# Context block over 16 samples: each load waits for the store one chunk back instead of two

## The chip, the cores and the metric

The kernel runs on one core of a Trainium2 chip. The metric is the device time of the program in microseconds (us), lower is better; three runs of the kernel before are given. One further execution was recorded by the hardware profiler, and every row below is from it.

## The reference

The input x has shape (16, 256, 128, 128), float32: 16 samples, 256 channels, 16384 positions. Each sample gets an attention-weighted mean over its positions, which is mapped through a 256 x 256 matrix and added back to every position:

```python
xf = x.reshape(n, c, h * w)
logits = jnp.einsum('ncs,c->ns', xf, w1) + b1
attn = jax.nn.softmax(logits, axis=-1)
pooled = jnp.einsum('ncs,ns->nc', xf, attn)
ctx = jnp.einsum('oc,nc->no', w2, pooled) + b2
return x + ctx[:, :, None, None]
```

The sum that is added to a sample is known only when the whole sample has been read, so a sample must lie in SBUF until its last chunk has been pooled.

## The kernel before

A sample is cut into CHUNKS = 16 chunks of 1024 positions. A chunk is 128 partitions x 2 halves of the channels x 1024 float32, which the profile gives as 1024.0 KB. SBUF holds SLOTS = 24 of them in the ring `xs`: one whole sample and half of the next. There are 256 chunks in all.

For every chunk PE makes the logits (L208, eight 128x512 matmuls), VectorE (DVE) takes their minimum (L301), ScalarE (ACT) takes the exponentials (L250), and DVE multiplies chunk and exponentials and sums (L308). After the sixteenth chunk of a sample DVE, PE and ACT make `context` (L316 to L333, L219, L256). From then on ACT adds `context` to the chunks of that sample in place (L262), one chunk ahead of each exponential of the next sample, and a chunk that has been added to may be stored. For the last sample DVE adds one half (L340).

All loads of x and all stores are issued by SyncE, in one queue and in a written order. First come the loads of the 24 slots. Then `stores_and_loads` runs once for each sample; for each chunk k it waits until ACT has added (`chunk_added`), issues the store of k (L152), waits until an earlier store has landed (`chunk_stored`), and issues the load that refills the slot of that earlier store (L141). LAG says how many places back that earlier store is. The load of global chunk c - LAG + 24 thus stands directly behind the store of chunk c. A landed transfer raises its semaphore by DONE = 16; the profile counts 16 DMA engines. Nothing else in the kernel uses LAG, apart from where the first sample starts to load (`first=LAG`) and where the last ones stop (`end=`).

In the order lists below, "waits chunk_stored0" on a load is the wait for the store of chunk 0 of a sample, "chunk_loaded8" is the wait for the load that last used the same semaphore, and "chunk_added2" on a store is the wait for ACT's addition.

Of the kernel before, what the change touches and what calls it, by code (L numbers as in the profile page):

```python
# [20 lines left out]
def context_block_kernel(nc: bass.Bass, x: bass.AP, w1: bass.AP, b1: bass.AP, w2: bass.AP, b2: bass.AP,  # L21
# [15 lines left out]
    ROUND = 3  # L37
    WARM_UPS = 12
    DONE = 16
    LAG = 2  # L40
    TOTAL = SAMPLES * CHUNKS
    LAST = SAMPLES - 1
    assert (ROUND * CHUNKS) % SLOTS == 0 and (ROUND * CHUNKS) % LOGIT_BUFS == 0
# [5 lines left out]
    with ExitStack() as ctx:  # L49
# [80 lines left out]
        def _(sp):  # L130
# [7 lines left out]
            def load(n, r, k, loads_before):  # L138

                wait(sp, chunk_loaded[k], loads_before)  # L140
                sp.dma_start(xs[:, slot(r, k)],  # L141
                             x_v[:, bass.ds(n, 1), :, k * CHUNK:(k + 1) * CHUNK]).then_inc(chunk_loaded[k], DONE)

            def stores_and_loads(n, r, first=0, end=CHUNKS):

                for m in range(3):
                    work_out((n + m) * (C * H * W) * 4)
                dma_ends = [work_out((n + m) * DONE) for m in range(3)]
                added = work_out((n + 1) * HALVES)
                for k in range(CHUNKS):  # L150
                    sp.wait_ge(chunk_added[k], added)
                    sp.dma_start(out_v[:, bass.ds(n, 1), :, k * CHUNK:(k + 1) * CHUNK],  # L152
                                 xs[:, slot(r, k)]).then_inc(chunk_stored[k], DONE)
                    if first <= k < end:
                        m, q = divmod(k - LAG, CHUNKS)
                        sp.wait_ge(chunk_stored[q], dma_ends[m + 1])
                        up, q = divmod(k - LAG + SLOTS, CHUNKS)
                        load(n + up, (r + up) % ROUND, q, dma_ends[up])
# [7 lines left out]
            for c in range(1, SLOTS):  # L166
                if c == SLOTS - 1:
                    sp.wait_ge(w2_transposed, HALVES * HALVES)
                load(c // CHUNKS, c // CHUNKS, c % CHUNKS, c // CHUNKS * DONE)
            stores_and_loads(0, 0, first=LAG)  # L170
            with sp.Fori(0, LAST // ROUND - 1) as i:
                for j in range(ROUND):
                    stores_and_loads(i * ROUND + (1 + j), (1 + j) % ROUND)
            for n in range(LAST - ROUND + 1, SAMPLES):

                stores_and_loads(n, n % ROUND, end=min(CHUNKS, TOTAL - SLOTS + LAG - n * CHUNKS))
            for k in range(CHUNKS):
# [210 lines left out]
```

## Time and profile before

| | us |
|---|---|
| median of 3 runs | 1476.0 |
| lowest and highest of them | 1446.36, 1478.7 |
| span of the profiled execution | 1461.5 |
| PE busy in it | 1046.1 (72%) |
| DVE busy in it | 938.4 (64%) |
| ACT busy in it | 829.0 (57%) |

For the profiled execution the span is the only time that is given; it lies between the lowest and the highest of the three runs. The table says that no compute engine is busy all the time. The DMA side is read from its own views: the busy share of the 16 engines together with the GB/s that they moved, and the waits of SyncE's queue.

### The profile page before, as it was taken

The page shows a single profiled execution, that of the slowest core. Times are in us where ns is not written, and L with a number is a line of the kernel's source. Part 1 is how long each engine was busy: PE and PEld are TensorE (multiplying, and loading weights), DVE is VectorE, ACT ScalarE, POOL GpSimd, SP SyncE. Part 2 cuts the span into 40 slices and gives each one's busy share as a digit, 9 for nine tenths or more (in the row PEclk, how much of TensorE's full clock was granted, in tenths as well). Part 3 has the DMA queues.
Part 4 walks back from the last instruction along what each step waited for, and adds up shares of the span by engine and source line. Part 5 has one row for each costly group of instructions (what it writes and reads, how often), then busy time and mean ns, then how long its engine had stood idle before and what let it go on. Part 6 is the DMA issues. An engine that isn't in the chain of part 4 may idle for free.

```text
span 1461.5 us, 9724 instructions
## 1 busy us (share of the span) xinstructions
PE 1046.1 (72%) x2204; PEld 431.4 (30%) x2204; DVE 938.4 (64%) x1701; ACT 829.0 (57%) x1025; POOL 0.7 (0%) x6
## 2 busy tenths in 40 slices
PE   9897778787778767677676677766766677666640
PEld 4343323233323223222232232322323222222220
DVE  6987777776777666565666565666656556555570
ACT  2386757666666646554555465554655555545562
POOL 0000000000000000000000000000000000000000
PEclk9999999999999998998999899999898989999975
DMA  9889999999999999999999999999999999999989
GB/s 358 339 309 420 419 420 420 420 420 420 421 420 420 421 412 345 330 339 341 341 364 366 360 350 348 359 356 359 365 354 333 339 333 338 341 327 335 335 322 394
DMA packets 140551, 537.65 MB, mean 368 GB/s; under 512 B 8912, under 2 KB 9168, under 8 KB 140496
## 3 DMA queue, kind: packets, MB, share of 16 engines
q1 hardware_dynamic: 139952, 536.91, 98.6%
q14 instruction: 51, 0.42, 0.1%
q10 hardware_dynamic: 544, 0.26, 0.1%
q8 instruction: 4, 0.07, 0.0%
HBM read 268.70 MB, written 268.44 MB: 368 GB/s over the span
## 4 chain that ended last, share of the span: by engine, by line
DMA 87%; DVE 5%; SPq 3%; ACT 1%; issue 1%; PE 1%; ACTq 0%; DVEq 0%
DMA out_dram<-xs 85%; DVE products L308 3%; SPq L141 2%; DVE logits L301 2%; DMA xs<-in_x_dram 2%; ACT xs L262 1%; PE logits L208 1%; PE mapped L219 0%; SPq L152 0%; ACTq L49 0%; ACT weights L256 0%; DVE w2T L295 0%; DVE weighted L321 0%; SPq L164 0%; SPq L162 0%
## 5 line engine op out<-in xcount | busy, mean ns | idle before, releaser
L208 PE MATMUL logits<-xs,neg_w 128*128 128x512 f32 x2048 | 1019.9, 649 | 323.5 <-DMA xs<-in_x_dram 290.9
L208 PEld LDWEIGHTS logits<-xs,neg_w 128*128 128x128 f32 x2048 | 405.5, 206 | 924.9 <-issue 783.0
L301 DVE TENSOR_SCALAR_CACHE_REDUCE logits<-logits,neg_b 128x1024 f32<-128x1024 f32 x256 | 330.7, 1292 | 446.0 <-PE logits L208 446.0
L308 DVE SCALAR_TENSOR_TENSOR products<-xs,exps 128x1024 f32<-128x1024 f32 x512 | 604.9, 1221 | 9.1 <-issue 9.1
L250 ACT ACTIVATE exps<-logits,neg_max 128x1024 f32<-128x1024 f32 x256 | 284.7, 1112 | 501.3 <-DVE logits L301 501.3
L262 ACT ACTIVATE xs<-xs,context 128x1024 f32<-128x1024 f32 x496 | 538.9, 1137 | 37.7 <-DVE context L333 37.7
L219 PE MATMUL mapped<-pooled,w2T 128*128 128x1 f32 x128 | 22.6, 298 | 45.4 <-DVE weighted L321 45.4
L250 ACT ACTIVATION_READ_ACCUMULATOR exps<-logits,neg_max 128x1 f32 x256 | 49.3, 193 | 0.0
L308 DVE DVE_READ_ACCUMULATOR products<-xs,exps 128x1 f32 x512 | 42.4, 83 | 0.0
L256 ACT ACTIVATE weights<-neg_max,neg_top 128x16 f32<-128x16 f32 x16 | 4.9, 308 | 63.8 <-DVE neg_top L316 63.8
L219 PEld LDWEIGHTS mapped<-pooled,w2T 128*128 128x128 f32 x128 | 21.8, 257 | 58.1 <-issue 58.1
L301 DVE DVE_READ_ACCUMULATOR logits<-logits,neg_b 128x1 f32 x256 | 36.3, 142 | 0.0
L333 DVE SCALAR_TENSOR_TENSOR context<-mapped,inverse,b_cols 128x2 f32<-128x2 f32 x16 | 3.5, 219 | 22.6 <-PE mapped L219 22.6
L340 DVE TENSOR_SCALAR xs<-xs,context 128x1024 f32<-128x1024 f32 x16 | 10.7, 749 | 0.0
L321 DVE SCALAR_TENSOR_TENSOR weighted<-pools,weights 128x16 f32<-128x16 f32 x32 | 4.3, 172 | 7.4 <-ACT weights L256 7.4
L235 PE MATMUL mapped<-xs 128*128 128x128 f32 x24 | 4.9, 396 | 1.5 <-POOL xs L184 1.5
L235 PEld LDWEIGHTS mapped<-xs 128*128 128x128 f32 x24 | 4.7, 306 | 1.5 <-POOL xs L184 1.5
L329 DVE RECIPROCAL inverse<-total 128x1 f32<-128x1 f32 x16 | 2.6, 163 | 0.6
L325 DVE SCALAR_TENSOR_TENSOR weighted<-sums,weights 128x16 f32<-128x16 f32 x16 | 2.7, 170 | 0.0
L316 DVE TENSOR_REDUCE neg_top<-neg_max 128x1 f32<-128x16 f32 x16 | 2.6, 165 | 0.0
L321 DVE DVE_READ_ACCUMULATOR weighted<-pools,weights 128x1 f32 x32 | 2.6, 82 | 0.0
L250 ACT ACT_TABLE_LOAD x1 | 1.3, 1283 | 1.8 <-issue 1.8
(13 smaller groups left out, 4.9 us busy)
## 6 DMA issues: line engine op xcount, KB each, us to landing
out_dram<-xs SPq DMA_DIRECT2D x256, 1024.0 KB, 16.0
xs<-in_x_dram SPq DMA_DIRECT2D x255, 1024.0 KB, 14.5
xs<-in_x_dram SPq DMA_DIRECT2D x2, 512.0 KB, 6.2
xs<-in_L_conv_w_dram ACTq DMA_DIRECT2D x1, 256.0 KB, 3.3
w_cols<-in_L_conv_w_dram SPq DMA_DIRECT2D x1, 1.0 KB, 2.5
neg_b<-in_L_conv_b_dram SPq DMA_DIRECT2D x1, 0.5 KB, 3.1
b_cols<-in_L_conv_b_dram ACTq DMA_DIRECT2D x1, 1.0 KB, 2.9
```

The costliest lines, as they stand in the source:

```text
L141: sp.dma_start(xs[:, slot(r, k)], x_v[:, bass.ds(n, 1), :, k * CHUNK:(k + 1) * CHUNK]).then_inc(chunk_loaded[k], DONE)
L208: last = nc.tensor.matmul(logits[:, buf, part], neg_w1[:, h, :], xs[:, slot(r, k), h, part], start=(h == 0), stop=(h == HALVES - 1))
L219: last = nc.tensor.matmul(mapped[:, oh:oh + 1], w2T[:, ch, oh * P:(oh + 1) * P], pooled[:, r, ch:ch + 1], start=(ch == 0), stop=(ch == HAL ...
L235: nc.tensor.matmul(mapped[:, 0:P], identity, identity, start=True, stop=True)
L250: nc.scalar.activation(exps[:, k % EXP_BUFS, :], logits[:, (r * CHUNKS + k) % LOGIT_BUFS, :], ACT.Exp, bias=neg_max[:, r, k:k + 1], scale= ...
L256: nc.scalar.activation(weights[:, r, :], neg_max[:, r, :], ACT.Exp, bias=neg_top[:, r:r + 1], scale=-1.0).then_inc(weights_ready, 1)
L262: nc.scalar.activation(xs[:, slot(r, k), h, :], xs[:, slot(r, k), h, :], ACT.Identity, bias=context[:, r, h:h + 1], scale=1.0).then_inc(ch ...
L301: nc.vector.tensor_scalar(y, y, neg_b1[:, 0:1], None, ALU.add, ALU.min, accum_out=neg_max[:, r, k:k + 1]).then_inc(min_ready, 1)
L308: last = nc.vector.scalar_tensor_tensor(out=products[:, k % EXP_BUFS, h, :], in0=xs[:, slot(r, k), h, :], scalar=1.0, in1=exps[:, k % EXP_ ...
L321: last = nc.vector.scalar_tensor_tensor(out=weighted[:, h, :], in0=pools[:, r, h, :], scalar=1.0, in1=weights[:, r, :], op0=ALU.mult, op1= ...
L333: nc.vector.scalar_tensor_tensor(out=context[:, r, :], in0=mapped[:, 0:HALVES], scalar=inverse[:, r:r + 1], in1=b2_cols[:, :], op0=ALU.mul ...
L340: nc.vector.tensor_scalar(xs[:, slot(r, k), 1, :], xs[:, slot(r, k), 1, :], context[:, r, 1:2], None, ALU.add).then_inc(chunk_added[k], 1)
```

## The change

The number LAG goes from 2 to 1. Behind the store of chunk k, SyncE now waits for the store of chunk k - 1 instead of that of k - 2, and then loads into the slot of k - 1.

```diff
-    LAG = 2
+    LAG = 1
```

It is used here:

```python
if first <= k < end:
    m, q = divmod(k - LAG, CHUNKS)
    sp.wait_ge(chunk_stored[q], dma_ends[m + 1])
    up, q = divmod(k - LAG + SLOTS, CHUNKS)
    load(n + up, (r + up) % ROUND, q, dma_ends[up])
```

On SyncE (SP), behind the loads of the 24 slots, at the first chunks of sample 0, before:

```order
L141 DMA xs<-in_x_dram 128x2x1024 [waits chunk_loaded7,w2_transposed]
L152 DMA out_dram<-xs 128x2x1024 [waits chunk_added0]
L152 DMA out_dram<-xs 128x2x1024 [waits chunk_added1]
L152 DMA out_dram<-xs 128x2x1024 [waits chunk_added2]
L141 DMA xs<-in_x_dram 128x2x1024 [waits chunk_loaded8,chunk_stored0]
L152 DMA out_dram<-xs 128x2x1024 [waits chunk_added3]
L141 DMA xs<-in_x_dram 128x2x1024 [waits chunk_loaded9,chunk_stored1]
```

The same place now:

```order
L141 DMA xs<-in_x_dram 128x2x1024 [waits chunk_loaded7,w2_transposed]
L152 DMA out_dram<-xs 128x2x1024 [waits chunk_added0]
L152 DMA out_dram<-xs 128x2x1024 [waits chunk_added1]
L141 DMA xs<-in_x_dram 128x2x1024 [waits chunk_loaded8,chunk_stored0]
L152 DMA out_dram<-xs 128x2x1024 [waits chunk_added2]
L141 DMA xs<-in_x_dram 128x2x1024 [waits chunk_loaded9,chunk_stored1]
L152 DMA out_dram<-xs 128x2x1024 [waits chunk_added3]
```

The first refilling load stands ahead of the third store instead of behind it, and so each later load stands one store earlier.

On SyncE at the head of the loop over the samples, before:

```order
L152 DMA out_dram<-xs 128x2x1024 [waits chunk_added0]
L141 ISA [waits chunk_loaded6,chunk_stored14]
L141 DMA xs<-in_x_dram 128x2x1024
L152 ISA [waits chunk_added1]
L152 DMA out_dram<-xs 128x2x1024
L141 ISA [waits chunk_loaded7,chunk_stored15]
L141 DMA xs<-in_x_dram 128x2x1024
```

and now:

```order
L152 DMA out_dram<-xs 128x2x1024 [waits chunk_added0]
L141 ISA [waits chunk_loaded7,chunk_stored15]
L141 DMA xs<-in_x_dram 128x2x1024
L152 ISA [waits chunk_added1]
L152 DMA out_dram<-xs 128x2x1024
L141 ISA [waits chunk_loaded8,chunk_stored0]
L141 DMA xs<-in_x_dram 128x2x1024
```

Store and load still alternate; the load behind the store of chunk 0 waited for the store of chunk 14 and now waits for that of chunk 15. The rows of PE, DVE, ACT and GpSimd are the same in both kernels.

## Rows read from the trace of the kernel before

**Rows 1.** The page: who bounds the span, and the rate in 40 slices

```profile
DMA  9889999999999999999999999999999999999989
GB/s 358 339 309 420 419 420 420 420 420 420 421 420 420 421 412 345 330 339 341 341 364 366 360 350 348 359 356 359 365 354 333 339 333 338 341 327 335 335 322 394
DMA 87%; DVE 5%; SPq 3%; ACT 1%; issue 1%; PE 1%; ACTq 0%; DVEq 0%
```

**Rows 2.** Waits of SyncE's queue: us in total, times, longest

```profile
SPq L141 <- DMA out_dram<-xs: 1008.1, 229, 6.7
SPq L152 <- ACT xs L262: 59.8, 14, 22.6
```

**Rows 3.** Waits of the engines: PE for loads, ACT for DVE

```profile
PE logits L208 <- DMA xs<-in_x_dram: 290.9, 174, 3.7
ACT exps L250 <- DVE logits L301: 501.3, 238, 10.4
```

**Rows 4.** Transfers issued from 240 to 549 us, with median us to landing

```profile
DMA packets 33588, 129.58 MB, mean 419 GB/s; under 512 B 1975, under 2 KB 1975, under 8 KB 33569
q1 hardware_dynamic: 33569, 129.42, 102.4%
out_dram<-xs SPq DMA_DIRECT2D x61, 1024.0 KB, 14.3
```

**Rows 5.** The same view from 549 to 1390 us

```profile
DMA packets 75416, 290.87 MB, mean 346 GB/s; under 512 B 4435, under 2 KB 4435, under 8 KB 75389
q1 hardware_dynamic: 75389, 290.65, 99.0%
out_dram<-xs SPq DMA_DIRECT2D x139, 1024.0 KB, 17.9
```

**Rows 6.** The store issued at 77.06 us, into an empty queue

```profile
out_dram<-xs SPq DMA_DIRECT2D x1, 1024.0 KB, 4.0
```

**Rows 7.** SyncE's timeline, start and duration of issues, two stretches

```profile
77.06 7.57 SPq L152 DMA_DIRECT2D out_dram<-xs  x3
84.73 0.42 SPq L141 DMA_DIRECT2D xs<-in_x_dram  x1
...
172.77 0.56 SPq L152 DMA_DIRECT2D out_dram<-xs  x1
...
187.46 0.39 SPq L141 DMA_DIRECT2D xs<-in_x_dram  x1
```

**Rows 8.** The chain that ended last, 172 to 554 us: start, duration

```profile
172.77 14.54 DMA out_dram<-xs
...
232.85 14.23 DMA out_dram<-xs
247.80 15.30 DMA out_dram<-xs
...
293.55 15.80 DMA out_dram<-xs
...
339.82 15.21 DMA out_dram<-xs
...
430.37 15.13 DMA out_dram<-xs
...
505.85 15.26 DMA out_dram<-xs
521.75 14.59 DMA out_dram<-xs
536.97 16.01 DMA out_dram<-xs
553.74 17.81 DMA out_dram<-xs
```

**Rows 9.** Instruction packets from 290 to 305 us, and from 540 to 560 us

```profile
q14 instruction: 4, 0.03, 0.5%
...
q14 instruction: 5, 0.04, 0.8%
```

**Rows 10.** Windows: length, PE, PEld, DVE, ACT, POOL busy, clock, DMA share, GB/s

```profile
40.00:60.00 20.00, 20.00 (x48) 8.93 (x47) 20.00 (x35) 6.44 (x12) 0.00 (x0) 1.00 1.03 409
84.00:86.00 2.00, 2.00 (x6) 0.95 (x5) 2.00 (x5) 1.78 (x4) 0.00 (x0) 1.00 0.44 174
88.00:90.00 2.00, 2.00 (x6) 0.91 (x5) 2.00 (x3) 2.00 (x3) 0.00 (x0) 1.00 0.76 104
92.00:94.00 2.00, 2.00 (x6) 0.80 (x6) 2.00 (x5) 2.00 (x4) 0.00 (x0) 1.00 1.00 412
1410.00:1419.00 9.00, 1.84 (x8) 1.78 (x8) 6.76 (x21) 2.94 (x5) 0.00 (x0) 0.61 0.23 92
```

## The prediction

> **What bounds the kernel now.** I read the page first. The chain that ended last is 87% DMA, and the busy share of the DMA engines is nine tenths in nearly every slice, but the GB/s under it has two levels: about 420 up to some 540 us, and 322 to 366 from there almost to the end [rows 1]. So the DMA stream sets the time, and something halves the kernel into a fast and a slow part without any engine looking idle. Second come the waits. SyncE stands 1008.1 us at the load, waiting for a store to land, and only 59.8 us at the store, waiting for ACT [rows 2]; PE waits 290.9 us for loads, ACT waits for DVE, which waits for PE [rows 3]. Compute follows the DMAs and gives a faster or slower stream through, so I cost nothing on it.
>
> Third, the two parts by themselves. From 240 to 549 us 61 stores are issued in 309 us, 5.07 us for a pair of store and load, each store landing 14.3 us after its issue, the engines 102.4% busy [rows 4]. From 549 to 1390 us there are 139 stores in 841 us, 6.05 us a pair, 17.9 us to landing, 99.0% busy [rows 5]. The difference is 0.98 us a pair. A packet of data (all packets less those under 512 B) took 1.024 x 16 x 309 / 31613 = 0.160 us in the fast part and 0.990 x 16 x 841 / 70981 = 0.188 us in the slow one. The engines are not idle there; their packets are longer.
>
> **What the change removes and adds.** No instruction is added, bar SyncE's one wait and load that move in the list. Three things change.
>
> (a) The work that lies queued. When a store lands, SyncE issues the next load: the store issued at 172.77 lands 14.54 us later [rows 8], at 187.31, and the load goes out at 187.46 [rows 7], 0.15 us behind. What still lies in the queue then is four transfers before (load, store, load, store) and two after (load, store). At 420 GB/s a transfer of 1.049 MB is 2.5 us, so that is 10.0 us before and 5.0 us after. A store into an empty queue needs 4.0 us to land [rows 6], 2.5 of it data, so 1.5 us are overhead. I take those and the 0.15 us as the time in which the queue must not run dry: 1.65 us. The slack is 8.35 us before, 3.35 us after. Even after, the queue as a whole doesn't run dry, so the engine that is last loses nothing directly.
>
> (b) But a store has landed only when the slowest of the 16 engines has done its part; an engine that is ahead of it has that much less queued. The chain shows the slowest one falling back in steps: most of its stores last about 14.2 us (14.23 at 232.85), and single ones 15.30, 15.80, 15.21, 15.13, 15.26, 14.59 and then 16.01 us [rows 8]. Above 14.23 these are 1.1, 1.6, 1.0, 0.9, 1.0 and 0.4, together 6.0 us, before the 1.8 of 536.97. I read them as instruction fetches, 4 packets beside the step of 293.55 and 5 ahead of the one at 553.74 [rows 9], which all fall on one DMA engine; that they do is inferred. The other fifteen go on and get ahead by as much. With 6.0 to 7.8 us of lead won by 553 us, where the slow part begins, and a slack of 8.35 us, a lead of 0.6 to 2.4 us must have been there at the start. So I read the slow part as the state in which the fifteen have used up the slack: they run dry and are all set going at the same moment by the next load.
>
> Why that should be slow: in step, all turn from storing to loading at once. The one place where the trace shows this by itself is the restart after the long wait at 77 to 85 us: from 88 to 90 us the share is 0.76 and the rate 104 GB/s, that is 0.76 x 16 x 2 us for 0.208 MB or 51 packets, 0.48 us each, while loads alone run at 409 GB/s (40 to 60 us) and the stream is at 412 from 92 us [rows 10]. Turning together costs; loading together doesn't.
>
> With a slack of 3.35 us the fifteen use it up when 1.0 to 2.8 us of steps have come: between the first step (248 us) and the third (340 us). From there I expect the pairs at 6.05 us, since the phase between the fifteen and the slowest is the same modulo a pair. That makes (549 - 340) / 5.07 = 41 to (549 - 248) / 5.07 = 59 pairs more at +0.98 us, 40 to 58 us; I take the middle, 50 us. The bounds of this unknown cost: below, nothing (the steps don't matter) or a gain (next part); above, the slow pairs from the first ones at 105 us on, 88 pairs and 86 us, and beyond that the loss of cover, since a stall of one of the fifteen, hidden before by a lead of 8 us, may be last now. A tenth of the 0.98 us excess more on all 227 pairs is 22 us; I leave it to the range.
>
> (c) Head and tail. The first refilling load goes out at 84.73 [rows 7]; it would follow the store landed at 77.06 + 4.0 = 81.06, 3.5 us sooner, into a queue whose share is 0.44 at 84 to 86 us [rows 10]: 2.5 us of transfer are taken out of the stream, 3 us with the earlier start. At the end the queue is at 0.23 for 9 us while the last chunk goes through the engines [rows 10]; the last load now stands one store earlier, worth up to 2.5 us. I take -5 us for both.
>
> The additions by ACT: between 105 and 1390 us no wait of SyncE's queue for them shows among the 14 [rows 2], which lie at the ends, and after the change a store is issued later against the loads, which gives ACT more room. Nothing.
>
> **Sum.** 1461.5 + 50 - 5 = 1506.5 us for the profiled span. The median of the runs is 14.5 us above that span; I add the same 45 us to it: 1521 us, 3% above 1476.
>
> **Rival 1: nothing changes (1446 to 1490).** The slow part may have nothing to do with the queue: the slowest engine, or the memory, is simply slower from 540 us on, and it always has two transfers to do, so it keeps its pace. For this speaks that the engines are 99% busy in the slow part [rows 5]; against it, that the slow part begins just where the steps add up to the slack. Then 1476 - 5 = 1471 us.
>
> The Trainium skill speaks for this one: DMA: Bandwidth & Descriptors, section Specifications, gives a limit of about 358 GB/s for the HBM share of a core beside a fabric ceiling of 435 GB/s. By it the slow stretch's 346 GB/s is the ordinary state and no wait can change it. The fast part's 419 GB/s over 309 us [rows 4] disagrees with it as a limit for one core alone, so I hold the rival at its chance from the rows and not higher. The same page, section Why a DMA increments its semaphore by 16 and not by 1, says that the engines of a DMA finish independently and the semaphore counts them, which is the step (b) above that no row shows directly.
>
> **Rival 2: faster (1330 to 1430).** What makes the slow part slow may be how far the last engine is behind (8 us, three transfers), not that the others start together. The shorter queue caps that distance at 3.35 us for the whole run. All 139 slow pairs at 5.07 us would give 139 x 0.98 = 136 us, 1476 - 136 - 5 = 1335 us; half of it 1403 us. For it: the pairs are fast as long as the distance is small. Against: 88 to 90 us, where nobody is behind and it is slow.
>
> **Rival 3: much slower (1600 and over).** The queue of two transfers runs dry for the last engine too, because a load needs longer than a store to start. The price is the missing time in each of 227 pairs; it decides from an overhead of 5.0 us, against 1.65 estimated. At 0.6 us a pair it is 136 us, 1612 us.
>
> **Chances.** Forecast (slow pairs earlier, 1495 to 1600) 0.50; rival 1 0.29; rival 2 0.17; rival 3 0.04. The range must leave out no more than 0.2: from 1400, which takes in the milder half of rival 2, to 1600, the upper bound 1476 + 86 - 5 with the 22 us and some more. The likeliest case alone is 1500 to 1580. A change under 2% (30 us) is about what can't be told from none. Slower by over 2%, above 1505.5: nearly all of the forecast and rival 3, less an onset so late that it costs under 30 us, 0.50. Faster: rival 2 bar its mildest end, 0.17. Same: 0.33.
>
> **What would show it.** In the profile after: the GB/s row falls from 420 to about 345 by 250 to 340 us instead of 540, and stays; the load's wait on SyncE ends with a store each time; a store lands in about two pairs less 0.5 us, 9.5 us in the fast part and 11.6 in the slow one; 84 to 86 us is fuller. If the row falls at 540 again, step (b) is wrong and rival 1 holds; if it never falls, rival 2; if the busy share falls well under 0.9, rival 3. The forecast fails most easily on the claim that the restart in step, and not the distance, makes packets long.

## The result: one store back is 6.5% faster

| | us |
|---|---|
| before, median of 4 runs | 1477.35 (1446.36 to 1486.99) |
| after, median of 4 runs | 1360.45 (1356.08 to 1372.73) |
| ratio after to before | 0.9355, 95% interval 0.9251 to 0.9458 |
| span of the profiled execution after | 1358.1 (before 1461.5) |

The forecast was 1521 us and slower; the kernel became faster by 117 us. A ratio compares only the fast runs of both kernels, those within 1.5% of the fastest, so it can differ a little from the quotient of the medians. The page of the kernel after, with the rows that answer to [rows 1], GB/s in 40 slices of the span:

```profile
DMA  9979999999999999999999999999999999999999
GB/s 358 392 259 417 418 395 420 414 405 402 393 408 420 397 403 396 373 398 371 395 414 417 395 379 417 387 412 419 381 412 392 382 379 405 420 395 399 405 401 392
DMA 84%; DVE 5%; SPq 4%; issue 2%; PE 2%; ACT 1%; ACTq 0%; DVEq 0%
```

The DMA stream bounds the kernel as before. But the second level is gone: no fall for good at 540 us. Slices at 371 to 399 GB/s alternate with others at 400 to 420 from one end of the stream to the other. The first dip comes earlier than before (395 in slice 6, some 170 to 204 us), and it ends.

Transfers of the kernel after, first those issued from 240 to 549 us, then those from 549 to 1290 us (count, size, median us to landing), to hold against [rows 4, 5]:

```profile
DMA packets 32351, 124.80 MB, mean 404 GB/s; under 512 B 1902, under 2 KB 1902, under 8 KB 32334
out_dram<-xs SPq DMA_DIRECT2D x60, 1024.0 KB, 9.6
```

```profile
DMA packets 76401, 294.66 MB, mean 398 GB/s; under 512 B 4496, under 2 KB 4496, under 8 KB 76372
q1 hardware_dynamic: 76372, 294.42, 101.7%
out_dram<-xs SPq DMA_DIRECT2D x140, 1024.0 KB, 9.9
```

A pair takes 309 / 60 = 5.15 us in the first stretch, against 5.07 before, and 741 / 140 = 5.29 us in the second, against 6.05. The mean packet of the second is 1.017 x 16 x 741 / 71905 = 0.168 us, against 0.188. So one store back is a little slower where two back was fast, and much faster where two back was slow.

The chain of the kernel after shows single long stores, start and duration:

```profile
281.00 9.41 DMA out_dram<-xs
291.05 11.10 DMA out_dram<-xs
302.79 10.30 DMA out_dram<-xs
313.72 9.34 DMA out_dram<-xs
323.69 9.32 DMA out_dram<-xs
```

Two stores are 1.0 to 1.7 us longer, and then the usual 9.3 us is back. In the kernel before, the usual 14.2 us did not come back after 536.97 us: from 549 us on the median store takes 17.9 us [rows 5, 8].

Head and tail. SyncE's issues behind the first loads and its last load, then the windows that answer to [rows 10] (length, PE, PEld, DVE, ACT, POOL busy, clock, DMA share, GB/s):

```profile
76.45 3.55 SPq L152 DMA_DIRECT2D out_dram<-xs  x2
80.44 0.38 SPq L141 DMA_DIRECT2D xs<-in_x_dram  x1
...
1290.95 0.38 SPq L141 DMA_DIRECT2D xs<-in_x_dram  x1
```

The last load of the kernel before:

```profile
1390.19 0.38 SPq L141 DMA_DIRECT2D xs<-in_x_dram  x1
```

The windows of the kernel after:

```profile
84.00:86.00 2.00, 2.00 (x6) 0.95 (x5) 2.00 (x3) 2.00 (x3) 0.00 (x0) 1.00 1.01 248
88.00:90.00 2.00, 2.00 (x6) 0.87 (x5) 2.00 (x5) 2.00 (x4) 0.00 (x0) 1.00 1.03 424
1316.00:1324.00 8.00, 0.00 (x0) 0.00 (x0) 7.67 (x12) 8.00 (x9) 0.00 (x0) 0.50 1.02 408
```

The first refilling load goes out at 80.44 us instead of 84.73, 4.3 us sooner, the last one at 1290.95 instead of 1390.19. From the last load to the end of the span it is 67.2 us, before 71.3. So the 103.4 us of the span are 4.3 at the head, 4.1 at the tail, and 95.0 between the first and the last refilling load, where pair for pair nothing but the rate differs.

### The profile page after: what moved, and what is told of

Read it like the earlier page. It is cut to its first block, busy times and chain, and to the rows that moved or that the text cites. A ratio compares the mean times of both kernels' runs of the same rounds, so it can differ in the third digit from the quotient of the medians.

```text
span 1358.1 us, 9728 instructions
## 1 busy us (share of the span) xinstructions
PE 1001.7 (74%) x2204; PEld 412.8 (30%) x2204; DVE 938.0 (69%) x1701; ACT 829.1 (61%) x1025; POOL 0.7 (0%) x6
## 4 chain that ended last, share of the span: by engine, by line
DMA 84%; DVE 5%; SPq 4%; issue 2%; PE 2%; ACT 1%; ACTq 0%; DVEq 0%
DMA out_dram<-xs 82%; SPq L141 4%; DVE products L308 3%; DVE logits L301 2%; PE logits L208 1%; ACT xs L262 1%; DMA xs<-in_x_dram 1%; SPq L152 0%; PE mapped L219 0%; ACTq L49 0%; ACT weights L256 0%; DVE w2T L295 0%; DVE weighted L321 0%; SPq L164 0%; SPq L162 0%
## 5 line engine op out<-in xcount | busy, mean ns | idle before, releaser
L208 PE MATMUL logits<-xs,neg_w 128*128 128x512 f32 x2048 | 977.5, 627 | 262.5 <-DMA xs<-in_x_dram 254.2
L208 PEld LDWEIGHTS logits<-xs,neg_w 128*128 128x128 f32 x2048 | 389.0, 198 | 838.0 <-issue 817.4
```

What stands on the lines that cost most here:

```text
L208: last = nc.tensor.matmul(logits[:, buf, part], neg_w1[:, h, :], xs[:, slot(r, k), h, part], start=(h == 0), stop=(h == HALVES - 1))
```

## The experiments

Each kernel is the one before (two back) unless it says otherwise, and was run beside it on the same chip; "ratio" is to the kernel before. Different experiments ran on different chips, where the kernel before had medians from 1468.59 to 1475.97 us, so differences of a few us between two experiments say nothing. In the edits, `wait_store(k - 1)` and `wait_load(...)` stand for the two lines that work out the semaphore and the count of such a wait, placed behind the kernel's own wait.

**e1, the depth without the place.** The change does two things at once: the queue is shorter, and the load refills a nearer slot. This kernel waits for the nearer store, but keeps the slot.

```diff
     wait_store(k - 2)
+    wait_store(k - 1)
     load(slot of k - 2)
```

> The load keeps its place of before (it refills the slot of the store two back), but waits for the store one back as well. Theory 1, distance: what made packets long was how far the slowest DMA engine had fallen behind the others, and the shorter queue caps that; then this kernel has the whole gain, 1355 to 1385 us, and no stretch under 370 GB/s. Theory 2, place: the gain comes from the load standing one store earlier, so that it reads another part of the rows while a store writes; then this kernel stays at 1450 to 1490 us. Theory 3, of the prediction, engines that restart in step: 1500 us or more.

Measured 1414.25 us, ratio 0.963 (0.957 to 0.970). The shorter queue alone gives about half of the gain, 54 us, and the place is worth about as much again (1414 against 1360 us): neither theory alone. There is no fall at 540 us, but no return to 420 GB/s either. The whole stream runs at a third level, below the changed kernel; first the 40 slices, then the transfers from 549 to 1300 us:

```profile
GB/s 356 364 274 390 383 389 397 381 396 365 374 374 390 399 378 382 372 378 376 401 362 376 402 373 387 393 374 392 395 386 374 349 384 371 414 389 407 400 356 394
DMA packets 74625, 287.83 MB, mean 383 GB/s; under 512 B 4388, under 2 KB 4388, under 8 KB 74595
```

**e2, one catch-up wait a sample.**

```diff
     wait_store(k - 2)
+    if k == 8:
+        wait_store(k - 1)
```

> As before (two back), but at chunk 8 of each sample SyncE also waits for the store one back, 15 waits in all. Theory 1: the lead of the fast engines is cut to about 3 us once in 16 pairs and wins only some 1 to 2 us until the next cut, so it never comes near 8 us; 1330 to 1375 us, perhaps better than one back, and 420 GB/s nearly all the time. Theory 2: 1450 to 1490 us. Theory 3: slow pairs after each cut, 1476 us or more.

Measured 1339.83 us, ratio 0.912 (0.907 to 0.917).

```profile
SPq L120 <- DMA out_dram<-xs: 142.3, 15, 9.8
```

Fifteen waits, 142.3 us of waiting in all, make the kernel before 129 us faster, without any other change of depth or place.

**e3, three back.**

```diff
-    LAG = 2
+    LAG = 3
```

> Loads wait for the store three back; six transfers lie queued when a load goes out, 13.3 us of slack. Theory 1 has two forms. If the distance itself (7 to 8 us) makes packets long, the rate falls at about the same time as before, 540 us, and the time is 1460 to 1560 us. If it is the running out of the slack, the rate falls later, at 700 us or after, and the time is 1380 to 1450 us. Theory 2: about 1360 or 1476 us by chance of the place, with no fall at a time that the steps explain.

Measured 1329.90 us, ratio 0.905 (0.901 to 0.910), below every range that I had written down. A deeper queue than before is faster too, and faster than the changed kernel. Its GB/s row:

```profile
GB/s 357 408 214 420 420 420 421 421 419 420 420 414 401 421 421 420 420 420 421 375 420 421 421 420 420 420 368 420 421 421 420 420 420 421 421 421 419 419 274 393
```

So going from four queued transfers to two and going from four to six both remove the slow part: the kernel before sits in a hole between its neighbours. Two things are new here beside the depth. The load refills the slot three back, and SyncE is held up while it issues, not only while it waits (the last section), so this run alone says nothing about the distance.

**e4, own store.** LAG = 0.

> Each load waits for the store issued just before it, so the queue is empty at every pair and all 16 engines restart together. If restarting in step costs only the empty time (1.65 us by the rows), a pair takes 5.0 + 1.65 = 6.65 us and the time is about 1460 + 60 = 1700 us with packets of 0.16 us. If turning from stores to loads in step makes packets long as at 88 to 90 us, a pair takes 8 us and more and the time is 2000 us or more.

One run, 2282.15 us. From 549 to 1390 us:

```profile
DMA packets 49416, 190.63 MB, mean 227 GB/s; under 512 B 2899, under 2 KB 2899, under 8 KB 49396
q1 hardware_dynamic: 49396, 190.46, 75.2%
out_dram<-xs SPq DMA_DIRECT2D x91, 1024.0 KB, 8.6
```

A pair takes 841 / 91 = 9.24 us, 2.6 us more than data and empty time (6.65), and the packets are 0.752 x 16 x 841 / 46517 = 0.218 us. An emptied queue costs more than its emptiness: the engines are busy for 6.95 us of a pair (0.752 of 9.24), against 5.19 (1.024 of 5.07) in the fast pairs, and idle for the other 2.3 us. That an emptied queue goes with long packets, as the prediction had it, is seen here. That restarting in step is what makes them long is argued: this kernel also loads into the slot of its own store.

**e5 and e6, one extra load that is meant for one engine.** Two back and one back, each with this at chunk 10 of sample 0:

```diff
+    sp.dma_start(extra[0:127, :], x_v[0:127, 0, 0, 0:256])
```

> As before (two back), with one more load of 127 rows of 1 KB into an unused tile, behind the load at chunk 10 of sample 0; a transfer of 127 rows should all go to one DMA engine and put it 5 us or more behind, once. If the slow part begins when the other fifteen have used up the slack of 8.35 us, it begins with the first sample now instead of at 540 us, and the time is 1520 to 1570 us. If the slow part has a cause of its own, the time is that of before plus 5 us, 1470 to 1485 us.

> The same extra load in the changed kernel (one back). Theory: with one back no lead of 8 us can arise, the fifteen wait for the burdened engine at once and all go on close together, so the 5 us are paid once: 1362 to 1375 us. If a lead of any kind makes the pairs slow for good, 1400 us and more.

Measured 1467.09 us, ratio 0.999 (0.994 to 1.004), and 1369.51 us, ratio 0.932 (0.924 to 0.939). For two back that looks like a refutation. But the timeline of SyncE shows that the attempt didn't make what it was meant to:

```profile
122.68 0.47 SPq L163 DMA_DIRECT2D extra<-in_x_dram  x1
123.20 9.47 SPq L155 DMA_DIRECT2D out_dram<-xs  x1
```

The store behind it took 9.47 us to issue, and nothing went into the queue meanwhile. The stream ran on at 414 GB/s up to 132 us and then fell short (windows of 130 to 132 and 136 to 140 us):

```profile
130.00:132.00 2.00, 2.00 (x6) 0.80 (x6) 2.00 (x5) 1.76 (x3) 0.00 (x0) 1.00 1.01 414
136.00:140.00 4.00, 2.43 (x6) 0.76 (x4) 3.53 (x10) 0.37 (x2) 0.00 (x0) 1.00 0.89 235
```

No lasting lead was made: from 140 to 200 us the last engine is 3.1 us behind the first, and was 2.4 us behind ahead of the extra load. The pair e10 and e11 repeats it in smaller pieces.

**e7, depth one with the place three back.**

```diff
-    LAG = 2
+    LAG = 3
     wait_store(k - LAG)
+    wait_store(k - 1)
```

> Waits for the store one back (and three back), but refills the slot three back, so the load stands two stores later than in the changed kernel, with the same two transfers queued. Depth one with the load at place one gave 1360 us, at place two 1414 us. If the place costs by itself and grows with the distance, 1450 us and more; if the difference lies in which rows load and store meet at, any value between 1350 and 1450; if it was only the second wait's instruction, 1414 us again.

Four runs from 1363.85 to 1399.60 us, median 1385.27. With two transfers queued, the places one, two and three back give 1360, 1414 and 1385 us: not a cost that grows with the distance of the slot, and too much scatter in the last to say more.

**e8, three back and one catch-up wait a sample.** The edits of e3 and e2 together.

> Three back, and at chunk 8 of each sample a wait for the store one back. If three back has lost its few slow stretches (368 and 375 GB/s) to a lead that grows to 9 us, cutting it helps by some us, 1320 to 1328 us. If the cut costs more than it saves (it empties the queue of the fast engines 15 times, some 1 us each), 1335 to 1345 us.

Measured 1337.10 us, ratio 0.911 (0.904 to 0.918), 7 us above three back alone. The two ran on different chips and the intervals overlap, so the waits bring no gain here; that they cost something is likely and not shown.

**e9, one single catch-up wait.**

```diff
+    if n == 13 and k == 8:
+        wait_store(k - 1)
```

> As before (two back), with one single wait for the store one back, at chunk 8 of sample 13, some 1180 us into the span. If the slow part is a state that lasts because the fast engines' lead lasts, the GB/s row goes from about 335 back to 420 right behind that wait and stays there to the last load: some 34 pairs at -0.98 us, 1435 to 1445 us. If the slow part belongs to the later part of the data or of the run, the row stays at 335 and the time at 1465 to 1475 us.

The median is 1453.03 us, ratio 0.981 (0.971 to 0.992): a gain of 1 to 3%, outside the 1435 to 1445 us expected. The chunk came at 1306 us, not 1180, so fewer pairs were left than I had reckoned. The row inside the execution is the better evidence:

```profile
GB/s 362 337 294 420 418 421 420 421 420 420 421 420 420 420 405 344 363 357 341 340 367 362 345 327 329 345 338 329 332 335 331 333 331 348 336 296 412 420 388 394
```

From slice 16 to slice 35 it is at the level of the kernel before. Then comes the wait of 11.0 us (slice 36, 296), and behind it 412 and 420. Windows ahead of it and behind it:

```profile
1200.00:1300.00 100.00, 70.98 (x139) 28.09 (x138) 59.31 (x108) 54.92 (x69) 0.00 (x0) 0.89 0.99 343
1320.00:1380.00 60.00, 45.24 (x106) 18.34 (x105) 45.55 (x84) 40.29 (x50) 0.00 (x0) 1.00 1.02 421
```

The kernel before has 336 GB/s from 1320 to 1380 us. So the slow part doesn't belong to the data, the addresses or the time: it is a condition of the stream that lasts, and in this execution one wait ended it.

**e10 and e11, three small extra loads.** Two back and one back, at chunks 6, 10 and 14 of sample 0:

```diff
+    sp.dma_start(extra[0:31, :], x_v[0:31, 0, 0, 0:512])
```

> As before (two back), with three loads of 31 rows of 2 KB into an unused tile behind the loads at chunks 6, 10 and 14 of sample 0. They are smaller than the single extra load tried before, which held up the whole queue; each should go to one DMA engine and put it 2 to 3 us behind. If that lead (6 to 9 us) starts the slow part, it begins in sample 1 and the time is 1520 to 1570 us; if all that counts is something late in the run, 1470 to 1480 us.

> The same three extra loads in the changed kernel (one back). Each is paid once by the engine that has it and no lead can build up: 1362 to 1380 us. 1400 us and more if the pairs stay long afterwards.

Two back: four runs from 1498.98 to 1583.89 us, median 1551.49, beside 1471.56 for the kernel before. They scatter too much for a ratio, but the lowest is above all seven runs of the kernel before (1453.63 to 1478.03). One back: 1374.35 us, ratio 0.931 (0.921 to 0.941). The GB/s rows, two back first:

```profile
GB/s 362 306 340 418 374 344 337 337 331 343 334 340 333 339 340 337 332 339 342 338 332 336 336 341 329 362 364 361 353 360 373 358 358 363 359 377 421 420 359 394
```

```profile
GB/s 359 383 264 377 344 355 419 400 388 413 403 398 368 371 405 420 375 418 390 403 398 403 419 393 385 402 375 412 404 415 410 366 419 390 418 408 397 419 410 389
```

The three loads start the slow part in slice 5, at some 165 us, instead of 540, and it stays for more than a thousand us. With one back the same loads cost three slices (377, 344, 355), and slice 7 is at 419. This is the difference between the two kernels in one picture.

**e12, four back.** LAG = 4.

> Loads wait for the store four back: eight transfers queued, 18.4 us of slack. If running out of slack is all that makes pairs slow, it never happens: 1318 to 1332 us and 420 GB/s throughout. If the loads come so late now that compute waits for them or the stores for ACT, 1335 us and more.

Measured 1338.96 us, ratio 0.912 (0.905 to 0.918). SyncE no longer waits for stores at all; it waits for ACT:

```profile
SPq L152 <- ACT xs L262: 938.6, 241, 24.1
```

The stream moves 410 GB/s from 549 to 1250 us. A store lands 13.9 us after its issue there, which at 2.5 us a transfer is five to six transfers and not the eight that I had expected: the stores now go out as ACT adds.

**e13, three transfers queued.** Between one and two back: the wait is for the load that stands behind the store of k - 2.

```diff
     wait_store(k - 2)
+    wait_load(the one issued behind the store of k - 2)
     load(slot of k - 2)
```

> Two back, and also a wait for the load that stands behind that store, so three transfers are queued when a load goes out (slack 5.85 us) against two (3.35) and four (8.35). If the long pairs stay only when the last engine is more than one whole pair (5 us) behind, a slack of 5.85 us just lets them, and the time is 1440 to 1520 us, with the fall earlier than 540 us. If small queues recover and only the deep one doesn't, 1360 to 1420 us.

Measured 1322.61 us, ratio 0.900 (0.893 to 0.907), the lowest median of all, and again below both ranges expected. From 549 to 1250 us:

```profile
DMA packets 75378, 290.72 MB, mean 415 GB/s; under 512 B 4432, under 2 KB 4432, under 8 KB 75351
out_dram<-xs SPq DMA_DIRECT2D x139, 1024.0 KB, 11.9
```

**e14, the three small loads with three back.** The edits of e3 and e10.

> Three back with the three extra loads that put two back into long pairs from 150 us on. If the lead is harmful only when it meets the slack, a lead of 6 to 9 us in a slack of 13.35 us does nothing at first: 420 GB/s behind the third extra load, 1335 to 1350 us, or a fall only later. If a lead of 8 us makes packets long by itself, the rate falls in sample 1 and the time is 1450 us or more.

Measured 1335.34 us, ratio 0.907 (0.899 to 0.915). Transfers issued from 200 to 500 us, three back first, then two back (e10), both with the same extra loads:

```profile
DMA packets 32415, 125.05 MB, mean 417 GB/s; under 512 B 1904, under 2 KB 1904, under 8 KB 32401
```

```profile
DMA packets 26269, 101.34 MB, mean 338 GB/s; under 512 B 1544, under 2 KB 1544, under 8 KB 26256
```

With six queued and the slot three back, the same loads do no lasting harm.

**e15, e16 and e17, six small loads.** In sample 0, with six, five and three transfers queued (three back; three back with the wait of e13; e13 itself).

> Three back with six extra loads of 31 rows in sample 0, 2 to 3 us each for one engine, 12 to 18 us in all against a slack of 13.35 us. If using up a deep queue is what makes pairs stay long, the rate falls to 340 to 360 GB/s in sample 1 and the time is 1450 to 1580 us. If only the queue of four does that, 1340 to 1370 us.

> Three back, and a wait for the load behind that store as well: five transfers queued, slack 10.85 us, with the same six extra loads. If depth decides, it falls like the one with six queued, 1450 to 1580 us. If the release behind a landed load protects it, 1330 to 1370 us.

> Two back with three transfers queued (the kernel of 1322.6 us) and the same six extra loads: the slack of 5.85 us is used up in sample 0, six times over. Both theories say it recovers: 1322 us plus what the extra loads cost one engine, 1330 to 1345 us. 1400 us or more would say that a large enough lead makes any queue stay slow.

Measured 1343.95, 1347.19 and 1343.50 us, ratios 0.912 (0.906 to 0.918), 0.915 (0.909 to 0.920) and 0.913 (0.908 to 0.919). All three fall for one or two slices (to 310, 299 and 279 GB/s) and recover.

**e18, four queued with the place three back.**

```diff
-    LAG = 2
+    LAG = 3
     wait_store(k - LAG)
+    wait_store(k - 2)
```

> Three back, and also a wait for the store two back: four transfers queued as in the kernel before, but each load refills the slot three back and stands one store later. If four queued is what stays slow, the GB/s row falls for good at some 540 us and the time is 1440 to 1490 us. If it needs the place of the kernel before as well, the row stays near 420 and the time is 1325 to 1370 us.

Measured 1331.62 us, ratio 0.910 (0.903 to 0.916). The queue is as long as that of the kernel before, a store landing 14.3 us after its issue, and the row is at 420 with dips that end at once:

```profile
GB/s 356 406 206 421 420 420 421 420 420 420 420 385 390 421 420 420 420 420 421 357 421 421 421 419 421 420 350 420 420 421 420 420 420 421 420 421 421 420 308 393
```

Windows at one such dip:

```profile
640.00:660.00 20.00, 14.97 (x32) 6.12 (x31) 13.37 (x25) 12.33 (x16) 0.00 (x0) 0.91 0.87 316
660.00:665.00 5.00, 3.71 (x10) 1.45 (x9) 4.62 (x8) 4.78 (x8) 0.00 (x0) 1.00 1.02 420
```

Here the share falls (0.87): the stream runs short for a moment, and then it is whole again. In the lasting part of the kernel before the share is 0.99 and the packets are long [rows 5].

**How far the last engine is behind.** The trace keeps the sixteen increments of each transfer's semaphore one by one, and the last of them is the landing. The time from the first to the last says how far the last engine is behind the first. In us, the median of the stores that land in the stretch (the largest in brackets where it matters), beside the rate:

| kernel | stretch, us | first to last landing | GB/s |
|---|---|---|---|
| before | 200 to 300 | 2.9 | 420 |
| before | 500 to 540 | 6.7 | 414 |
| before | 600 to 1380 | 10.0 | 346 |
| after | 549 to 1280 | 2.3 (4.3) | 398 |
| e1 | 549 to 1280 | 2.7 (4.3) | 383 |
| e9, ahead of the wait | 1200 to 1300 | 10.4 | 343 |
| e9, behind the wait | 1320 to 1380 | 2.5 | 421 |
| e10 | 200 to 500 | 10.4 | 338 |
| e13 | 549 to 1250 | 4.1 (6.0) | 415 |
| e14 | 200 to 300 | 8.1 | 420 |
| e15 | 200 to 300 | 9.5 | 411 |
| e17 | 150 to 200, then 200 to 500 | 9.4, then 4.1 | 297, then 419 |
| e18 | 105 to 1250 | 2.7 (6.1) | 415 |

A single engine is behind. In the kernel before, from 600 to 1380 us, the last increment comes 7.5 us after the one before it, and the other fifteen lie within 2.4 us. Which engine it is, and whether it is always the same, the increments don't say. Four readings follow. The extra loads of e10 do what they were meant to do: the lead rises from 2.1 us over 3.0 and 5.8 to 8.0 us (stores landed at 112, 118, 141 and 163 us), nearly all of it between the last increment and the one before, and the rate falls behind the last of them. The slow part comes and goes with this lead, in the kernel before, in e9 and in e10. A lead of 8 or 9 us does no harm by itself, where six transfers are queued and the slot is three back (e14, e15). And e18 never had such a lead, because each of its dips brought it down (from 4.7 us at 600 to 640 us to 1.6 at 660 to 700), so it doesn't show that four queued with the slot three back would recover from one.

## Why the prediction was wrong, step by step

**What bounds the kernel** was read rightly: the DMA stream, with compute following. The gain lies in it, 95.0 of 103.4 us between the first and the last refilling load.

**(a) The queue's depth.** A store was to land after two pairs less 0.5 us, 9.5 us; it is 9.6 and 9.9. The queue doesn't run dry as a whole (101.7% busy), so rival 3 falls.

**(b) One engine falls back, and that starts the slow part.** This was right for the kernel before. The time from the first to the last landing grows in steps from 2.8 us (the store landed at 252 us) to 8.7 us (at 553 us), 5.9 us where the prediction added up 6.0. That the lead starts the slow part is shown by e10, and that removing it ends the slow part by e9. Each of the six steps between 250 and 550 us follows a packet of the instruction queue (queue 14), five of them within 7 us and the first by 17; those at 273 and 411 us raised nothing. That fits instruction fetches as their source and doesn't prove it.

Less well founded is what the prediction said happens then, that the fifteen use up the slack and restart in step. With four transfers of 3.0 us queued less 1.65 us, the lead that uses up the slack is about 10.4 us there (an estimate), and 10.0 is measured, so the slack does seem to be used up. But the fifteen land within 2.4 us of each other in the slow part and within 2.7 us in the fast stretch from 200 to 300 us, so they are not more in step there. In e4 all sixteen land within 0.7 us. That e4's dear restart, 2.6 us a pair, is what makes the packets of the kernel before long is not shown.

**The step that failed is the next one**: "From there I expect the pairs at 6.05 us, since the phase between the fifteen and the slowest is the same modulo a pair." The slack of 3.35 us was used up, even earlier than forecast (395 GB/s in slice 6, and 308 in one stretch of 8 us at 302 us, where the chain above has its long stores; the lead reaches 3.7 us before 549 us), but the pairs didn't stay long. The usual store was back within a few pairs, so the stretch from 240 to 549 us cost only 0.08 us a pair, and the rest gained 0.76 us a pair. The term of +50 us came out as -95 us. What keeps the pairs long in the kernel before doesn't do so with two queued, and I had taken it for something that any lead brings once it fills the slack. I used one state of one kernel as the price of another kernel's state, with no row of the latter.

**(c) Head and tail** were put at -5 us and are -8.4 us (4.3 and 4.1).

**The rivals.** Rival 1 is out: e10 moves the start of the slow part and e9 its end. With it goes the sentence of the Trainium skill (DMA: Bandwidth & Descriptors, section Specifications) that stood beside it, about 358 GB/s as the limit of a core's HBM share: e13 holds 415 GB/s over 701 us, and for one core running alone the measurement decides. Rival 2 forecast the right direction and the right size (1335 to 1403 us for the whole and the half), and what was to show it, a row that never falls, is what came. Its reason, the distance of the last engine by itself, falls by e14 and e15, which hold 420 and 411 GB/s with 8.1 and 9.5 us of it. Both have the slot three back. With the slot two back no run had such a lead and a deeper queue, so there the distance and the used-up slack are not told apart. I held against this rival that 88 to 90 us is slow with nobody behind. That was true, and it said only that a restart is dear, not that it would go on.

**What stays open** is why four queued transfers with the load in the slot two back hold the long pairs. Of the others, those whose lead reached the slack recovered: two queued (after, e11), three (e13, e17) and five (e16). Four and six with the slot three back (e18, e3) never had a lead that filled their queue, up to 6.1 and 9.3 us by 1250 us against 8.35 and 13.35. In e13, e16 and e17 the last thing that a load waits for is a landed load and not a landed store, as in the kernel before; no run with three or more queued and a lead that fills the queue separates this from the depth. And the place matters by itself: 1360, 1414 and 1385 us with two queued, e1 at 383 GB/s throughout with a lead of only 2.7 us. Where in the rows load and store meet is a candidate; no run here separates the rows in HBM from the slots in SBUF.

## What to carry to other kernels

A DMA stream that is 99% busy can still be in a bad condition. Hold the GB/s of its slices against each other, and compute the mean packet. If the rate falls at some point and never returns, put in one catch-up wait and see whether it comes back. The depth of this load-and-store queue has no smooth optimum: the neighbours with one, three and four back, and the one with three queued, were 6 to 10% better, on both sides. So try each depth and each place, odd ones too, rather than argue from one. Don't price a state of the changed kernel with the rows of the same-looking state of the old one unless something in the trace shows that it lasts there.

## What the runs showed of the hardware

Loads and stores mixed in one queue reach 420 GB/s (the kernel before up to 540 us, e3, e18); with the queue emptied at each pair they reach 227 (e4). Extra loads of few rows hold up SyncE's issuing: behind one of 127 rows the next store took 9.47 us to issue (e5), and with six of 31 rows and three back (e15), stores behind them took up to 4.8 us:

```profile
113.02 4.82 SPq L155 DMA_DIRECT2D out_dram<-xs  x1
```

A deep queue does it without any extra load. With three back (e3) the median issue from 300 to 500 us takes 1.7 us for a load and 2.0 us for a store, against 0.4 us for both in the kernel before:

```profile
406.67 2.80 SPq L141 DMA_DIRECT2D xs<-in_x_dram  x1
409.65 2.07 SPq L152 DMA_DIRECT2D out_dram<-xs  x1
```

SyncE then waits only 176.6 us for stores in all, against 1008.1 [rows 2]. Some limit on what may lie queued would do that; no run here measures it.
